# Two transformer layers with cross-attention: x of the third and fourth batch group loaded at another place in the load queue

## The diff under test

The two loads of x for groups 2 and 3 are issued right behind the constants, ahead of the wait for the first keys. Before, they stood behind the first queries of group 0 and ahead of the gate rows. Nothing else changes; the loads keep their semaphore, and the reader its wait.

```diff
@@ block.sync
             sp.dma_start(scol[:, :, :], s_cols_in).then_inc(s["consts"], 16)
             sp.dma_start(diag[:, :], diag_in).then_inc(s["consts"], 16)
+            for g in range(2, G):
+                sp.dma_start(x[:, Q * g:Q * g + Q, :], x_in[Q * g:Q * g + Q].rearrange("b s d -> s b d"))\
+                    .then_inc(s["x_rest"], 16)
             sp.wait_ge(s["klo_done"], 1)
             sp.dma_start(kstA[:, :, :], ctxT_in[:, :, GT:2 * GT]).then_inc(ctxT_ld[1], 16)
...
             queries_in(0, 0, 0)
-            for g in range(2, G):
-                sp.dma_start(x[:, Q * g:Q * g + Q, :], x_in[Q * g:Q * g + Q].rearrange("b s d -> s b d"))\
-                    .then_inc(s["x_rest"], 16)
             sp.wait_ge(s["rows_set0"], 2)
             for part in range(ZP):
                 part_made(sp, part)
```

## What the kernel has to compute

```python
x = x + mlstm_attention(layernorm(x), ctx, ctx, gate weights, ln_scale)   # 8 heads of 32
x = x + ffn_silu(layernorm(x), w_gate, w_up, w_down)                      # hidden 768, int weights / 127
x = x + cross_attention(layernorm(x), ctx, mask, W, diagonal)
x = x + ffn_ternary(layernorm(x), w1, w2, h1, h2, w3)                     # hidden 1024
# in the first step, by head:
#   ig, fg = gates of [q, k, v];  cs = cumsum(log_sigmoid(fg))
#   log_D = cs[s] - cs[t] + ig[t] where t <= s;  D = exp(log_D - max log_D)
#   C = (q k^T / sqrt(32)) * D;  h = C v / max(|sum C|, exp(-max log_D)), then normalised
```

## Where the time went without the edit

| what | before |
|---|---|
| median time, three runs | 566.83 us |
| the profiled execution's own time, and its span | 570.13 us, 568.5 us |
| busy in the span: PE, DVE, ACT, POOL | 96%, 57%, 42%, 13% |
| chain that ended last | PE 58%, issue 7%, POOL 2%, DVE 1% |
| loads `x<-x_in`: number, size of each, median from issue to landing | 4, 512 KB, 4.5 us |
| issue of the last constant (`diag`, L291) | 6.15 us |
| SyncE's wait behind it (L293, for the lower half of the first keys) | 4.1 us |
| first read of x of group 2 (L1303) | 28.11 us |

### Profiler output for the unedited kernel

One profiled execution on the slowest core, in us unless ns is written; L12 is line 12 of the kernel. 1 busy time (PEld: TensorE's weight loads), 2 busy tenths in 40 slices (PEclk: granted clock), 3 DMA queues, 4 the chain that ended last, 5 costly groups with the idle time before them and its releaser, 6 DMA issues.

```text
span 568.5 us, 8405 instructions
## 1 busy us (share of the span) xinstructions
PE 543.5 (96%) x2773; PEld 454.2 (80%) x2773; DVE 324.0 (57%) x792; ACT 236.7 (42%) x440; POOL 72.6 (13%) x107
## 2 busy tenths in 40 slices
PE   7898897999999999899999999999999999999996
PEld 5677775889888888778888878888788889788886
DVE  6676789678787778763443463434553444543333
ACT  6444656447978743461122351122341122531111
POOL 6232324011502323000000000000000000000000
PEclk9998999899999999999999999999999999999999
DMA  5666337154986786200000100000100000000001
GB/s 174 194 184 180 112 96 193 37 161 167 360 294 213 220 308 205 74 1 0 1 0 1 37 2 1 0 1 0 38 0 1 1 1 29 9 1 0 1 0 39
DMA packets 29860, 47.44 MB, mean 83 GB/s; under 512 B 3392, under 2 KB 21184, under 8 KB 29440
## 3 DMA queue, kind: packets, MB, share of 16 engines
q1 hardware_dynamic: 24848, 30.14, 17.0%
q0 software_dynamic: 4848, 16.78, 9.2%
q10 hardware_dynamic: 128, 0.05, 0.0%
HBM read 40.27 MB, written 2.10 MB: 75 GB/s over the span
## 4 chain that ended last, share of the span: by engine, by line
PE 58%; issue 7%; POOL 2%; DVE 1%; POOLq 0%; DVEq 0%
PE ps L938 57%; POOL rstd L453 1%; POOL h L560 1%; PE ps L594 0%; PE ps L902 0%; DVE qr L1562 0%; DVE x L1550 0%; DVE xn L1314 0%; DVE alT L1589 0%; DVE xT L1321 0%; POOL w L549 0%; POOLq L560 0%; POOL w L551 0%; PE ps L893 0%; DVE ot L1642 0%
## 5 line engine op out<-in xcount | busy, mean ns | idle before, releaser
L938 PE MATMUL ps<-hBt,h 128*128 128x512 f32 x512 | 117.6, 390 | 0.0
L938 PE MATMUL ps<-hA,h 128*128 128x512 f32 x512 | 117.4, 390 | 0.0
L1277 ACT ACTIVATE h<-ps,scol 128x512 f32<-128x512 f32 x64 | 44.1, 690 | 175.5 <-PE ps L938 175.3
L938 PEld LDWEIGHTS ps<-hA,h 128*128 128x128 f32 x512 | 95.9, 188 | 20.5 <-DVE hA L1616 0.5
L938 PEld LDWEIGHTS ps<-hBt,h 128*128 128x128 f32 x512 | 95.8, 188 | 20.4 <-DVE hBt L1616 0.6
L938 PE MATMUL ps<-xT,w 128*128 128x512 f32 x256 | 61.8, 396 | 1.0 <-DVE xT L1321 1.0
L938 PEld LDWEIGHTS ps<-xT,w 128*128 128x128 f32 x256 | 46.3, 188 | 15.0 <-issue 5.3
L1634 DVE CAST hBt<-h 128x512 fp32r<-128x512 f32 x32 | 13.7, 427 | 73.8 <-ACT h L1277 73.8
L1634 DVE CAST hA<-h 128x512 fp32r<-128x512 f32 x32 | 13.7, 427 | 70.1 <-ACT h L1277 70.1
L453 POOL TENSOR_TENSOR rstd<-ve,mhalf 128x4 f32<-128x4 f32 x16 | 17.1, 1066 | 262.6 <-DVE ve L1309 262.6
L1260 ACT ACTIVATE silD<-ps,scol 128x512 f32<-128x512 f32 x32 | 22.0, 689 | 45.3 <-PE ps L938 45.3
(11 more groups left out here) (176 smaller groups left out, 884.3 us busy)
## 6 DMA issues: line engine op xcount, KB each, us to landing
looked<-w_all_in SPq DMA_DIRECT2D x16, 704.0 KB, 5.6
h<-w_all_in POOLq DMA_DIRECT2D x16, 512.0 KB, 6.6
V<-ctx_in SPq DMA_DIRECT2D x8, 512.0 KB, 4.5
Qb<-xT SPq DMA_DIRECT2D x64, 64.0 KB, 2.7
w<-w_all_in POOLq DMA_DIRECT2D x3, 1024.0 KB, 6.9
x<-x_in SPq DMA_DIRECT2D x4, 512.0 KB, 4.5
kstA<-ctxT_in SPq DMA_DIRECT2D x4, 512.0 KB, 4.9
kstC<-ctxT_in SPq DMA_DIRECT2D x4, 512.0 KB, 6.9
```

The costliest lines, as they stand in the source:

```text
L938: last = mm(o, a, b, start=(k == 0 and p == 0), stop=(k == n_k - 1 and p == 1))
L1277: fn(h32[:, m % 2, :], ps[:, 2 + m % 4, :], ACT.Gelu, scale=scol[:, L + 1, m:m + 1])\
```

## On the chip

The kernel needs nearly the same time, 0.34% less.

In 22 runs of each kernel the median is 565.57 us after the change (564.28 to 569.93) against 568.64 us before (564.25 to 569.68). The ratio is 0.9966 with a 95% interval of 0.995 to 0.9982, a gain of about 1.9 us (1.0 to 2.8). The two medians lie 3.1 us apart and the two means 2.0 us (568.05 and 566.08 us); I go by the ratio. A second comparison on a single chip, 12 runs against 23, gave 0.9964 (0.994 to 0.9989).

A forecast was written before the change was run, and what follows sets the result against it. The prediction took the kernel as a chain bound by TensorE, which idles 1.70 us for the gate rows. Gain 1.0 less 0.2 is 0.8 us: 566.8 - 0.8 = 566.0 us, range 564.0 to 567.8 us.

The forecast's parts named there:

- x of groups 2 and 3 is never waited for in either order: VectorE, opening: it does not read this x before 28 us, so no wait for x before or after the change.
- the rows' issue would not itself come earlier: SyncE's queue, opening: the gate rows' issue (20.72 us) stays, as SyncE waits for them to be made in both versions.
- The term of the rows' earlier landing: Start of the attention units: without the 1 MB in front, gate rows land 1.0 us earlier, at most 1.70 us.
- the bound: TensorE's wait for the gate rows: the whole 1.70 us was the most their earlier landing could gain.
- the megabyte at 289 GB/s: Transfer engines, 21 to 24 us: at this rate 1 MB of x is about 3.6 us of transfer.
- the 24 us of the forecast: Old place of x: issued at 18.49 us, estimated done by about 24 us, overlapping most of the rows' flight.
- The wait of 1.70 us: TensorE at the start of the attention units: idle from about 23.63 us until the gate rows land, 25.33 us.
- The term for the gate exchange: VectorE's wait for gate pre-activations: they follow loads displaced by the early megabyte; 0.2 us of loss.
- about as far back as was forecast: Opening loads: the early megabyte pushes the second key load and the values back by about 1 us.
- The sum: Whole kernel: 1.0 us from earlier rows less 0.2 us at the gate exchange, a gain of 0.8 us.
- carried whole to the end: Rest of the kernel: a chain bound by TensorE carries the net gain of 0.8 us to the end.

## Looking back

### Why the prediction was right in place and direction, and too small

The main cause is shown: in the kernel before, 1 MB of x (the batch groups 2 and 3) was still on the transfer engines when the first gate rows were sent, the small transfers that TensorE's first exponent product reads, and TensorE had nothing left to do until they landed. With x moved to the front the rows take 3.25 us from issue to use (their flight) instead of 4.61 us in the two profiled executions. With the megabyte early and once more at the old place they took 5.96 us, and the gain was gone (ratio 1.0003); with it behind the rows 3.27 us; with half of it left in front 3.27 us.

Point by point:

- That x of groups 2 and 3 is never waited for in either order held. Its first read came at 28.11 us before and 27.45 us after, 9.6 and 20.7 us behind its issue, and without a wait. Placed behind the rows instead, it held VectorE up for 6.83 us, and the kernel took 569.74 us (ratio 1.0032), so the early idle stretch was the place for it.
- That the rows' issue would not itself come earlier held: SyncE still waits for the rows to be made. From the end of the 16 first filler products (TensorE's products whose results are not used) to that issue it took 11.09 us before and 11.14 us after.
- The term of the rows' earlier landing was mis-sized. It was given as 1.0 us and at most 1.70 us; it measured 1.36 us in the profiled pair, and the bound was no bound. With a full megabyte at the old place three traces showed 4.61, 5.24 and 5.96 us, and without it, or with half, five traces showed 3.24 to 3.27 us. The trace that the forecast rested on was the shortest of the three. The forecast also reckoned the megabyte at 289 GB/s, which is a mean over three microseconds in which the load ended: by single microseconds the engines moved 377 to 380 GB/s. Its second half landed at 24.4 us, close to the 24 us of the forecast. The wait of 1.70 us was read as the whole of what could be won, but where the flight varies from run to run the wait varies with it (3.05 us in the longest, with the same filler), while without the load it is the same each time.
- The term for the gate exchange (the gate pre-activations moved to where VectorE reads them), 0.2 us of loss, measured 0.04 us: from ScalarE's issue of the pre-activations to VectorE's use it took 2.45 us before (14.82 to 17.27) and 2.49 us after (15.46 to 17.95). The values landed 6.0 instead of 5.2 us after their issue, about as far back as was forecast, but the windows show 333 GB/s from 12 to 15 us and only 138 GB/s from 15 to 18 us after the change: most of the displaced bytes were in by the time the exchange started.
- The sum had no term for the clock. Of 58 runs of the kernel before, 17 had a mean granted clock below 0.992; of 34 runs of the kernel after, none. On the same chip the means were 0.9932 and 0.9955. Why the clocks differ is not shown. It is shown that the clock can fall behind idle time in the opening: in the kernel after with six filler products fewer, TensorE was idle for 1.70 us again, the clock fell to half right behind (the windows gave 0.59 and then 0.50), and six of its 12 runs were below 0.992. But in the profiled execution of the kernel before the clock stayed at 1.00 behind the same 1.70 us, and its two stretches at half clock came later, from 49 and from 100 us. With the megabyte loaded twice TensorE was idle for 3.05 us, the clock stayed at 1.00, and only one of 12 runs was below 0.992.
- How much of the gain is clock stays open. The mean gain on one chip was 1.85 us (568.78 to 566.93). Runs with a clock of 0.998 or more took 566.07 us before (5 runs) and 564.58 us after (8 runs), which would leave 0.4 us for the clock; but the mean clocks of these two lots, 0.9982 and 0.9990, still differ. The runs at exactly 0.996, eleven of each kernel, took 567.27 and 566.70 us, only 0.6 us apart. Within the kernel before, the 17 runs below 0.992 took 570.89 us at a mean clock of 0.9898, 4.8 us more than the five at 0.9982, so 0.001 of clock goes with nearly 0.6 us, and the 0.0023 between the kernels with about 1.3 us (an estimate). The clock's share thus lies anywhere from 0.4 to 1.3 us. The run with fewer filler products does not decide it: its clock was lower by 0.0027 and its mean time only 0.3 us longer, which 12 runs of each cannot place within a microsecond. That the rows' 1.36 us are carried whole to the end, as was forecast, is for the same reason not shown closely: at equal clocks the kernels differ by 0.6 to 1.5 us.

The forecast gain of 0.8 us thus stands against 1.9 us (1.0 to 2.8). The forecast of 566.0 us lies close to the measured median of 565.57 us in part because it started from the first three runs of before, 566.83 us, which were faster than the median of the 22, 568.64 us.

The last of the rows to land, `Lr<-zp`, is issued by ScalarE and not from SyncE's queue, where x stood. It was late all the same (with the megabyte loaded twice, 18 packets of ScalarE's queue moved only between 25 and 26 us), so it was not only order in one queue that held the rows back. The Trainium skill, in "DMA: Bandwidth & Descriptors", section "Queues, rings and completion order", states that each transfer engine takes turns between the queues that have work for it, packet by packet. By that, a transfer on ScalarE's queue would be slowed by a load on SyncE's without standing behind it; the DMA share of 1.09 from 22 to 23 us, while the rows were under way, and the loss of 1.36 us or more, agree. How much of the loss is order and how much is sharing was not tried.

The flight varied with the time that the megabyte in front of the rows itself took to land. The longest times from issue to landing of its two loads are the last figures below: for the kernel before, for the kernel before with five filler products more, and for the kernel with the megabyte at both places (the second time it is loaded):

```profile
DMA to landing us min/median/max: 3.8/4.5/5.3
DMA to landing us min/median/max: 4.7/5.3/6.0
DMA to landing us min/median/max: 4.6/5.7/6.8
```

Added to the issue of the second load they give 24.4, 25.0 and 25.7 us, and the first exponent product started at 25.33, 25.84 and 26.55 us, 0.8 to 0.9 us behind each. The transfer engines were on the mean only half busy by then (a share of 0.55 from 23 to 24 us in the kernel before), so the rows landed behind the last bytes of the load, and not behind the bulk of it. Why these were later in one execution than in another remains open, and so does whether the rows waited for them or for what held both up; no run varied anything that would tell.

### What to carry to other kernels

Look for bulk loads without haste that stand just ahead of a small transfer for which the critical engine waits, and send them where the transfer engines are idle; moving enough of them that the rest is through in time is as good as moving all, and moving them too far back turns the wait over to their own reader. Do not take the wait of one trace as the most that can be won: behind the same megabyte the rows flew 4.61, 5.24 and 5.96 us in three traces. And when TensorE's clock falls in some runs, give the granted clock of every run beside its time before a difference of two profiled spans (here 5.6 us) is taken for the effect of a change (here 1.9 us); two profiled executions of the same kernel after differed by 3.6 us.

### What the runs showed of the hardware

Behind an idle time of TensorE of 1.70 us the granted clock went from 1.00 to 0.50 in the profiled execution of the kernel with less filler, and it did not go so in every run: the mean clocks of its 12 runs lay in two lots of six. Idle time was not enough by itself, either: behind 1.70 us in the kernel before and 3.05 us in the kernel with the megabyte at both places the clock stayed at 1.00. The Trainium skill, in "TensorE: Matmul & The Clock Gate", Part 1, states that the array's clock is gated to half when the engine has been idle and that activity releases it; the trace agrees in the one execution in which it fell there, with products of 512 columns taking 0.63 us at 0.50 and 0.39 us at 1.00, and the two others with 1.70 and 3.05 us of idle time show no fall. The 16 filler products at the very start, the same code in all kernels, took 5.26 to 6.58 us, and with them the issue of the gate rows came at 20.56 to 21.41 us, which by itself moves the end of the opening by more than half a microsecond.
